# First unit's rows projected in place, contexts normalised by POOL, the first net ahead of the last turned context

## What was changed

The first unit's q and k rows are no longer fetched through DRAM. A second weight array, made on the host (`w_unit`, with each head's columns repeated three times), gives the rows straight from two projections; ACT rounds them, and DVE mixes high and low parts into slot 0. Six matmuls on pad values run on PE ahead of the first loads' landing. The loads of the stream and of constants move into the first and the last pass of the batch loop. A turned context is copied out of its bank by ACT; DVE only inverts the sums, and POOL multiplies and adds. In the expert block the first net goes ahead of the last turned context, whose copy moves behind the block's start.

```diff
-def normalise_context(dve, c, pair, wait_added, src):
-    for j, at in enumerate(V_COLUMN):
-        dve.reciprocal(c.inverse[:, j], turned[:, :, :, at + HEAD])
-    dve.drain()
...
-        last = dve.tensor_tensor(c.context[:, :, j], turned[:, :, :, at:at + HEAD], ... ALU.mult)
+def stage_context(act, c, pair, src, wait_ready):
+    act.wait_ge(c.turned, pair + 1)
+    if wait_ready:
+        act.wait_ge(c.ready, PAIR * pair)
+    turned = src[:].rearrange("p (n j c) -> p n j c", n=TILES * GROUP, j=PAIR)
+    act.copy(c.context_raw[:], turned[:, :, :, 0:HEAD + 1]).then_inc(c.staged, 1)
+def invert_context(dve, c, pair, wait_ready):
+    dve.wait_ge(c.staged, pair + 1)
...
+    dve.reciprocal(c.inverse[:], c.context_raw[:, :, :, HEAD]).then_inc(c.inverted, 1)
 def add_context(pool, c, stream, pair, b, second, wait_added=True):
+    pool.wait_ge(c.inverted, pair + 1)
...
+    for j in range(PAIR):
+        pool.tensor_tensor(c.context[:, :, j], ... ALU.mult).then_inc(c.ready, 1)
...
 # SyncE
-            load_slot(0)
             load_slot(1)
             load_slot(2)
-            for c in range(4):
-                ... load of a quarter of the stream
+                    if first:
+                        load_stream(g)          # in body, behind spread_shift
...
 # ACT
+            first_unit_high(0, ps_bank[0])
+            first_unit_high(1, ps_bank[1])
-            first_qk(0, c.ps_turned)
-            first_qk(1, ps_ctx)
+            first_qk(0, ps_k[1])
+            first_qk(1, ps_k[2])
...
 # DVE
+            def first_unit_rows(i, src, rows):
+                low = 1 + i
+                dve.wait_ge(unit_highs, i + 1)
+                dve.tensor_scalar(unit_part[:, i, :], unit_high[:, i, :].bitcast(F32), high_sign[:, low:low + 1],
+                                  pad_value[:, i:i + 1], ALU.mult, ALU.add).then_inc(unit_parts, 1)
+                dve.wait_ge(unit_parts, i + 1)
+                dve.scalar_tensor_tensor(rows[:, 0, :], src[:], row_kind[:, low:low + 1], unit_part[:, i, :],
+                                         ALU.mult, ALU.add).then_inc(unit_rows, 1)
...
-                        if at == CONTEXT_AFTER[1]:
-                            normalise_context(dve, c, 2 * b, not first, bank("context", 1))
+                        if at == CONTEXT_AFTER[1] + 2:
+                            invert_context(dve, c, 2 * b, not first)
...
 # PE, attention
                 if what == "context":
-                    pe.wait_ge(c.ready, 2 * b + n)
+                    pe.wait_ge(c.staged, 2 * b + n)
...
+            for n in range(6):
+                pe.matmul(ps_k[1 + n % 2][:], k_aug[:, 3, 0:P], q_aug[:, 3, :], start=True, stop=True)
             pe.wait_ge(xT_loaded, DMA)
+            pe.wait_ge(w_unit_loaded, DMA)
+            for i in range(2):
+                pe.matmul(ps_bank[i][:], w_unit_sb[:, i, :], xT_sb[:], start=True, stop=True
+                          ).then_inc(unit_projected, 1)
             pe.wait_ge(w_loaded, DMA)
...
+                if u == 0:
+                    pe.wait_ge(unit_rows, 2)
+                else:
+                    pe.wait_ge(slot_loaded[u], slot_loads(u, 1))
...
 # PE, experts: body, and ahead of it
                         gate_up(b, s, first)
+                    if s == 0 and first:
+                        turn_context(pe, c, ident, 2 * BATCHES - 1, 1, c.ps_turned)
-            turn_context(pe, c, ident, 2 * BATCHES - 1, 1, c.ps_turned)
             body(0, first=True)
```

More of the change, by code:

```diff
@@ L146, in q_head_tile, with slot_loads, build @@
     return (i + 2) % GROUP, i // GROUP % TILES
-def slot_loads(times):
-    return DMA * 2 * times
-def build(nc, x, xT, w_qkv, w_nets, w_downs, gate_wT, expert_bias, out):
+def slot_loads(g, units):
+    return DMA * 2 * (units - (g == 0))
+def build(nc, x, xT, w_qkv, w_unit, w_nets, w_downs, gate_wT, expert_bias, out):
     q_rows = nc.dram_tensor("q_rows", [HEADS, ROWS, SEQ], F32).ap()
@@ L176, in build @@
         c = ContextState(nc, whole)
-        attention(nc, r, c, stream, nets_high, nets_low, nets_down, downs_high, downs_low, ident, x_tiles, xT, w_qkv,
+        attention(nc, r, c, stream, nets_high, nets_low, nets_down, downs_high, downs_low, ident, x_tiles, xT, w_qkv, w_unit,
                   w_nets, w_downs, gate_wT, expert_bias, q_rows, k_rows, shift_rows)
@@ L247, in __init__ @@
         self.context_T = ctx.enter_context(nc.sbuf_tensor("context_T", [P, PAIR, SEQ], F32))
-        self.inverse = ctx.enter_context(nc.sbuf_tensor("inverse", [P, PAIR, TILES, GROUP], F32))
+        self.inverse = ctx.enter_context(nc.sbuf_tensor("inverse", [P, TILES * GROUP, PAIR], F32))
         self.context = ctx.enter_context(nc.sbuf_tensor("context", [P, TILES, PAIR, GROUP, HEAD], F32))
+        self.context_raw = ctx.enter_context(nc.sbuf_tensor("context_raw", [P, TILES * GROUP, PAIR, HEAD + 1], F32))
         self.ps_turned = ctx.enter_context(nc.psum_tensor("ps_turned", [P, SEQ], F32))
+        self.ps_sum = ctx.enter_context(nc.psum_tensor("ps_sum", [P, SEQ], F32))
         self.copied = ctx.enter_context(nc.semaphore("context_copied"))
         self.turned = ctx.enter_context(nc.semaphore("context_turned"))
+        self.staged = ctx.enter_context(nc.semaphore("context_staged"))
+        self.inverted = ctx.enter_context(nc.semaphore("context_inverted"))
         self.ready = ctx.enter_context(nc.semaphore("context_ready"))
@@ L261, in turn_context, with add_context @@
     last.then_inc(c.turned, 1)
-def normalise_context(dve, c, pair, wait_added, src):
-    turned = src[:].rearrange("p (t h c) -> p t h c", t=TILES, h=GROUP)
-    dve.wait_ge(c.turned, pair + 1)
-    for j, at in enumerate(V_COLUMN):
-        dve.reciprocal(c.inverse[:, j], turned[:, :, :, at + HEAD])
-    dve.drain()
-    if wait_added:
[L272 to L282, removed]
+def stage_context(act, c, pair, src, wait_ready):
[6 more added lines that the diff above has]
+    dve.wait_ge(c.staged, pair + 1)
+    if wait_ready:
+        dve.wait_ge(c.ready, PAIR * pair)
+    dve.reciprocal(c.inverse[:], c.context_raw[:, :, :, HEAD]).then_inc(c.inverted, 1)
+def add_context(pool, c, stream, pair, b, second, wait_added=True):
+    pool.wait_ge(c.inverted, pair + 1)
+    if wait_added:
+        pool.wait_ge(c.added, pair)
+    for j in range(PAIR):
+        pool.tensor_tensor(c.context[:, :, j],
+                           c.context_raw[:, :, j, 0:HEAD].rearrange("p (t h) e -> p t h e", t=TILES),
+                           c.inverse[:, :, j].rearrange("p (t h) -> p t h", t=TILES).unsqueeze(3)
+                           .to_broadcast([P, TILES, GROUP, HEAD]),
+                           ALU.mult).then_inc(c.ready, 1)
+    pool.wait_ge(c.ready, PAIR * (pair + 1))
     n = PAIR * GROUP * HEAD
@@ L439, in load_weights, with attention @@
                  ).then_inc(r.weights_loaded[i], DMA)
-def attention(nc, r, c, stream, nets_high, nets_low, nets_down, downs_high, downs_low, ident, x_tiles, xT, w_qkv,
+def attention(nc, r, c, stream, nets_high, nets_low, nets_down, downs_high, downs_low, ident, x_tiles, xT, w_qkv, w_unit,
               w_nets, w_downs, gate_wT, expert_bias, q_rows, k_rows, shift_rows):
@@ L460, in attention @@
         w_sb = sb("w_sb", [P, 3 * HIDDEN])
+        w_unit_sb = sb("w_unit_sb", [P, 2, P])
+        unit_high = sb("unit_high", [P, 2, SEQ], F32R)
+        unit_part = sb("unit_part", [P, 2, SEQ])
+        row_kind = sb("row_kind", [P, ROWS // HEAD])
+        high_sign = sb("high_sign", [P, ROWS // HEAD])
+        pad_value = sb("pad_value", [P, 2])
         qk_raw = sb("qk_raw", [P, 2, SEQ])
@@ L472, in attention @@
         ps_k = [psum(f"ps_k{i}", [P, SEQ]) for i in range(3)]
-        ps_ctx = psum("ps_ctx", [P, SEQ])
+        ps_ctx = c.ps_sum
         def bank(*use):
@@ L485, in attention @@
         w_loaded = sem("w_loaded")
+        w_unit_loaded = sem("w_unit_loaded")
+        row_kinds = sem("row_kinds")
+        row_signs = sem("row_signs")
+        unit_projected = sem("unit_projected")
+        unit_highs = sem("unit_highs")
+        unit_parts = sem("unit_parts")
+        unit_rows = sem("unit_rows")
         stream_loaded = sem("stream_loaded")
@@ L560, in spread_shift, with load_stream, load_consts @@
                                  ).then_inc(shift_loaded, DMA)
+            def load_stream(part):
+                n = BATCHES * TILES // GROUPS
+                sp.dma_start(stream[:, part * n:(part + 1) * n, :], x_tiles[:, part * n:(part + 1) * n, :]
+                             ).then_inc(stream_loaded, DMA)
+            def load_consts():
+                sp.dma_start(r.gate_w[:], gate_wT).then_inc(r.consts_loaded, DMA)
+                sp.dma_start(r.bias[:], expert_bias.unsqueeze(0).to_broadcast([P, EXPERTS])
+                             ).then_inc(r.consts_loaded, DMA)
+                sp.dma_start(nets_down[:].rearrange("p n d -> p (n d)"), w_downs).then_inc(r.downs_loaded, DMA)
             def body(b, first=False, last=False):
```

(72 more changed lines are left out.)

12 lines of the change are left out of this document (5 added, 7 removed).

## The program it belongs to

```python
# x: (8, 512, 128) f32; 16 heads of 8; w_qkv: (128, 384)
q, k, v = split_heads(x @ w_qkv)
probs = softmax(q @ k.T / sqrt(128))                    # per batch and head, 512 x 512
x = layernorm(x + merge_heads(probs @ v))
scores = sigmoid(x @ gate_w.T)
inds = top_k(scores + expert_bias, 8)
combine = 2.826 * selected / selected.sum()             # zero for experts not chosen
y = sum_e combine[e] * ((silu(x @ w_gate[e].T) * (x @ w_up[e].T)) @ w_down[e].T)
y = y + (silu(x @ shared_gate_w.T) * (x @ shared_up_w.T)) @ shared_down_w.T
return layernorm(x + y)
```

## Baseline

| what | value |
|---|---|
| time, median of 3 | 718.38 us (716.48 to 720.23) |
| the profiled execution: time, span | 717.01 us, 715.3 us |
| granted TensorE clock, mean | 0.965 |
| busy over the span: PE, DVE, ACT, POOL | 95%, 81%, 63%, 49% |
| busy from 210 to 260 us (attention): PE, DVE, ACT, POOL | 49.08, 47.26, 41.41, 18.59 us of 50 |
| maxima in that stage, DVE, each; x2 in one run | 682 ns; 1.28 us |

### Profiler output for the unedited kernel

One profiled execution on the slowest core, in us unless ns is written; L12 is line 12 of the kernel. 1 busy time (PEld: TensorE's weight loads), 2 busy tenths in 40 slices (PEclk: granted clock), 3 DMA queues, 4 the chain that ended last, 5 costly groups with the idle time before them and its releaser, 6 DMA issues. The chain is left out here.

```text
span 715.3 us, 13700 instructions
## 1 busy us (share of the span) xinstructions
PE 678.9 (95%) x3558; PEld 373.8 (52%) x3558; DVE 580.4 (81%) x1149; ACT 448.0 (63%) x843; POOL 348.0 (49%) x373
## 2 busy tenths in 40 slices
PE   3799999999999999999998899999999999999995
PEld 1343333433334334343322777777777777777773
DVE  1888998999999999999972577887879797978655
ACT  2058787888879888798886454545454544545431
POOL 3033252433424243252333666668676776676673
PEclk8569999999999999999999999999999999999998
DMA  5833241422514224142102305060513314050601
GB/s 180 256 110 88 84 141 52 138 73 83 157 47 139 86 59 154 54 149 68 49 4 109 129 2 237 0 252 0 198 53 120 131 46 205 15 236 0 251 1 29
DMA packets 34279, 74.89 MB, mean 105 GB/s; under 512 B 4144, under 2 KB 13488, under 8 KB 30032
## 3 DMA queue, kind: packets, MB, share of 16 engines
q1 hardware_dynamic: 33440, 72.38, 29.2%
q0 software_dynamic: 816, 2.23, 1.1%
HBM read 58.61 MB, written 15.99 MB: 104 GB/s over the span
## 5 line engine op out<-in xcount | busy, mean ns | idle before, releaser
L762 ACT ACTIVATE probs<-ps_k 128x512 f32<-128x512 f32 x500 | 262.7, 606 | 52.2 <-PE ps_k L868 47.5
L805 DVE TENSOR_REDUCE maxima<-ps_bank 128x1 f32<-128x512 f32 x384 | 245.3, 682 | 27.4 <-PE ps_bank L861 22.3
L1113 POOL TENSOR_TENSOR hidden<-gated,weights 128x512 f32<-128x512 f32 x128 | 189.1, 1493 | 93.1 <-DVE gated L1213 79.5
L1152 ACT ACTIVATE silu<-ps_gate 128x512 f32<-128x512 f32 x136 | 80.7, 599 | 134.8 <-PE ps_gate L1257 134.6
L861 PE MATMUL ps_bank<-k_aug,q_aug 32*128 32x512 f32 x384 | 147.6, 510 | 11.9 <-DMA q_aug<-q_rows 8.3
L868 PE MATMUL ps_k<-q_aug,k_aug 32*128 32x512 f32 x500 | 154.2, 488 | 3.8 <-ACT probs L762 2.2
L881 PE MATMUL ps_ctx<-probs,v_ones 128*32 128x512 f32 x1024 | 139.6, 618 | 0.8 <-ACT probs L762 0.8
L868 PEld LDWEIGHTS ps_k<-q_aug,k_aug 32*128 32x128 f32 x500 | 63.9, 184 | 124.7 <-ACT probs L762 107.7
L1213 DVE TENSOR_TENSOR gated<-silu,ps_up 128x512 f32<-128x512 f32 x128 | 85.6, 683 | 45.3 <-PE ps_up L1257 26.9
L625 POOL TENSOR_TENSOR shift<-shift_raw,ones 16x128 fp32r<-16x128 f32 x31 | 13.8, 445 | 180.6 <-ACT shift_raw L730 180.6
L805 DVE TENSOR_REDUCE maxima<-ps_turned 128x1 f32<-128x512 f32 x128 | 87.1, 680 | 3.0 <-PE ps_bank L861 1.7
(11 more groups left out here) (127 smaller groups left out, 824.0 us busy)
## 6 DMA issues: line engine op xcount, KB each, us to landing
weights<-combine_rows SPq DMA_DIRECT2D x32, 1024.0 KB, 7.6
k_aug<-k_rows SPq DMA_DIRECT2D x32, 256.0 KB, 2.7
q_aug<-q_rows SPq DMA_DIRECT2D x32, 256.0 KB, 2.9
q_rows<-qk_high SPq DMA_DIRECT2D x16, 256.0 KB, 2.9
k_rows<-qk_high SPq DMA_DIRECT2D x16, 256.0 KB, 3.5
net_raw<-w_nets POOLq DMA_DIRECT2D x17, 128.0 KB, 2.4
xT_sb<-xT SPq DMA_DIRECT2D x8, 256.0 KB, 2.8
q_rows<-qk_low SPq DMA_DIRECT2D x8, 256.0 KB, 3.1
```

The source lines that it names most:

```text
L762: act.activation(probs[:, t, h, :], score_slot(i, last)[:], ACT.Exp, scale=ATT_SCALE).then_inc(exp_done, 1)
L805: dve.tensor_reduce(maxima[:, parity, TILES * h + t:TILES * h + t + 1], bank("q", (i - UNIT * AHEAD) % SCORES)[:], AX_X, ALU.max).then_inc ...
L1113: pool.tensor_tensor(hidden[:, s % RING, :], gated[:, s % UP_RING, :], r.weights[:, e, :], ALU.mult).then_inc(hidden_done, 1)
L1152: act.activation(silu[:, s % UP_RING, :], ps_gate[s % 2][:], ACT.Silu).then_inc(silu_done, 1)
```

## On the chip

The kernel now needs 1.6% less time.

| | before | after |
|---|---|---|
| time, median | 717.43 us (716.14 to 720.23, 4 runs) | 705.64 us (704.75 to 708.06, 4 runs) |
| ratio, 95% interval | | 0.9837 (0.9802 to 0.9871) |
| the profiled execution: time, span, granted clock | 717.01 us, 715.3 us, 0.965 | 708.06 us, 706.4 us, 0.959 |

What follows compares the result with a forecast made beforehand. The prediction took DMA to hold PE at the start, then DVE's maxima to pace it, and DVE, with PE nearly full, to bound attention. Savings of 5.5 + 3 + 1 = 9.5 us off 718.4 gave 708.9 us; expected 708.5, between 702 and 713.

Steps and rivals of the forecast that it cites:

- three terms: Start of the kernel, contexts in attention, end of attention: 5.5 + 3 + 1 = 9.5 us saved.
- The start: Before the first exponential: rows made in place spare PE the trip through DRAM, 5.5 us saved net.
- The first score: Start, on PE: first score at 11 to 12.5 us, was 18.43, with projections at the row's 2.05 us pace or slower.
- two low parts: Start, on DVE: low parts at and inside the maxima cost about 1.3 us, as DVE also waits less.
- The fetch of the second unit's rows through DRAM: Start: slots of unit 1 still come through DRAM but are wanted only ten microseconds later; no cost counted.
- The contexts in attention: Attention: DVE drops 0.65 us at each of fifteen turned contexts; 3 us of it counted as saved.
- A third of 10 us: Attention: DVE's fifteen savings of 0.65 us make 10 us; with PE nearly full, a third counted, 3 us.
- The step to the experts: End of attention: PE idles 1.11 us behind ACT's 0.58 us copy; the copy leaves that path, 1 us saved.
- The rival of the forecast: Attention: ACT closes the loop with PE, copies cost 6 us and more, stream quarters 3 us; about 721 us; slower 0.02.

## Review

### Why the prediction was nearly right in sum, and where its steps missed

The forecast was 708.5 us (702 to 713), measured were 705.64 us, 11.8 us less than before, where 9.5 us had been summed up from three terms. **The main cause is the start: with the first unit's rows made in place the first score comes at 10.46 us and not at 18.43 us, and with this part alone the kernel took 708.34 us beside 716.98 (ratio 0.9882, 0.9834 to 0.9929).**

*The start, forecast as 5.5 us: mis-sized.* The mechanism held. PE waited for a trip of the rows through DRAM, 8.27 us idle before the first score, and nothing else; behind it DVE's maxima, 0.6 us apart, carried any gain on to the first exponential. That one came 7.66 us sooner (31.26 us, before 38.92). Two terms were off. The first score was put at 11 to 12.5 us, since the projections were costed at half the clock throughout; they took 3.06 us for the first two, and 1.88 us for the next two, at full clock. The six early matmuls have a small part in that: with them the clock is full at 5.0 to 7.2 us and the first maximum comes at 9.87 to 11.00 us in five executions, without them at 8.4 and 11.30 us, where before it came at 19.26. The projections bring the clock up on their own. And DVE was charged 1.3 us for two low parts; the first ends at 10.67 us, before there is a maximum to take, so only the second, 0.6 us, counts. The fetch of the second unit's rows through DRAM was rightly left out but for a little: PE shows one wait of 0.49 us for it at 20.20 us:

```profile
20.20 1.30 PE L928 MATMUL ps_bank<-k_aug,q_aug 32*128 32x512 f32 x2 [0.49 <-DMA q_aug<-q_rows]
```

*What the start gives back.* The forecast had no term for the clock behind the projections. In both executions TensorE's clock is at 1.2 GHz (a granted clock of 0.50) while DVE paces PE, and comes back to 2.4 GHz at 48.0 and 48.2 us. The first batch thus starts with 9 us at half the clock before and with 17 us after; by its 25th exponential the lead is 4.65 us, no longer 7.66. Two windows of after (length, busy time and count of PE, PEld, DVE, ACT and POOL, granted clock, DMA share, GB/s) show the rates of PE on either side, 29 matmuls in 6 us against 217 in 32 us:

```profile
42.00:48.00 6.00, 6.00 (x29) 1.56 (x22) 3.75 (x8) 3.12 (x7) 1.78 (x2) 0.50 0.62 201
48.00:80.00 32.00, 30.82 (x217) 12.02 (x216) 30.10 (x51) 27.35 (x56) 9.44 (x18) 1.00 0.39 119
```

When it comes back changes from one execution to the next. In a kernel with the same start and only POOL's split of the down weights moved two units ahead, the clock was full again at 39.1 us, 9.0 us behind the first exponential and not 17, with the same moved loads in the same windows:

```profile
39.00:42.00 3.00, 3.00 (x25) 0.98 (x28) 2.18 (x4) 2.62 (x6) 2.46 (x3) 0.98 0.82 251
42.00:48.00 6.00, 6.00 (x47) 2.84 (x51) 5.55 (x10) 5.24 (x12) 1.11 (x2) 1.00 0.59 188
```

PE makes 25 matmuls in the first window, 12 in the same window of after, at a DMA share of 0.82 (0.91 in after), and by the 25th exponential this kernel's lead over the one before is 8.85 us, as it was at the first (8.78). So the moved loads do not slow the first batch noticeably. Where no later stretch of half the clock falls into it, the first batch takes 45.77 us with 10.9 us at half the clock, 46.58 with 12.7 and 48.13 with 16.9. That the clock costs the 3 us is read from these executions; the attempt to hold the clock up with added matmuls failed (it stayed at half, and the kernel took 738.21 us), so what a first batch at full clock would save was not measured. The Trainium skill ("TensorE: Matmul & The Clock Gate", What's actually happening) says that the throttled state is the default and that activity releases it. The start of the trace agrees in part: behind the early matmuls and the first projections the clock is full at 7.2 us; but the same kernel with added matmuls, PE counted busy 97% of the time, was left at half for 58 us.

*The contexts in attention, forecast as 3 us: mis-sized.* A third of 10 us was taken by a guess. What each batch at full clock takes is the same in every trace: 43.2 us with DVE's normalising (before, and with the start alone), 42.4 us with POOL's. That is 0.4 us for each context. The 13 contexts of the first seven batches make 5.2 us, three fifths of the DVE time that was costed for them (0.65 us each, 8.5 us), and that was costed a little high, as the reciprocal that stays on DVE takes 0.34 us and not 0.25. ACT's copies of 0.43 us did not eat the gain. The time of this part alone was not resolved: 714.17 us beside 716.98, ratio 1.0002 (0.9955 to 1.0048), as six of its ten executions took 711.55 to 714.28 us and four, at mean clocks of 0.941 to 0.945, 722.33 to 723.6.

*The tail of attention: no great term of its own.* In the last batch a bank is freed by DVE's normalising, and that stood behind the choice of experts on DVE. The waits of PE from 370 to 392 us, of the kernel before, of the kernel with the start alone changed, and of after:

```profile
PE ps_bank L416 <- DVE context L274: 2.3, 1, 2.3
```

```profile
PE ps_bank L420 <- DVE context L278: 1.7, 1, 1.7
```

```profile
PE ps_bank L429 <- DVE combine L421: 1.2, 1, 1.2
```

With ACT freeing the bank, PE waits 1.2 us for the chosen experts themselves, not 1.7 or 2.3 us for a product behind them. The last batch takes 42.06 us in place of 43.19 (start alone changed; both with 3.4 us of half clock at 365 us): 1.1 us, of which 0.8 us is what every other batch gains from its contexts. Before, it was 44.62 us, with a second such stretch of clock.

*The step to the experts, forecast as a gain of 1 us: wrong, it became a loss of 1.1 us.* The idle PE was put down to ACT's copy, as that was the last row ahead of it, and the copy was the last in the kernel before (POOL's closing step ended at 391.94 us, the copy at 393.91). But all engines meet at the end of the block, and POOL has work there too: the split of the down weights, two instructions of 2.37 us, stands behind the last product of a context, which now waits for DVE's reciprocal and takes POOL 0.80 us more. The second part of the change, the products on POOL, made POOL the last. Its closing step ends 2.85 us after the last exponential (at 384.56 us, and the next block starts at 384.8), where it ended after 1.81 us with the start alone changed. With the contexts alone changed, and the copy left where it was, POOL's closing step ended at 388.24 us, behind the copy (387.74), and the 1.0 us was lost in full. The closing step of POOL, before and after (length in ns, start in us):

```profile
L444 POOLq DRAIN  x1: 3874/3874/3874, 388.1 to 388.1; - x1
```

```profile
L457 POOLq DRAIN  x1: 3879/3879/3879, 380.7 to 380.7; - x1
```

With the split moved two units ahead, the first expert matmul followed the last exponential after 2.22 us and not 3.28.

The third part, the new order, gained nothing. With the last context turned first again, as before, PE's idle time was the same (1.57 us beside 1.56), and the second expert batch began 0.15 us sooner after attention. What the new order saves ahead of the first `silu`, it loses in the first expert batch: from its first `silu` to that of the next batch go 38.1 us in all profiled executions with the new order but the one with added matmuls (38.5), and 37.3 us in all with the old one. That POOL's products for the last context, now behind the first nets, delay that batch is likely, but was not tried by itself.

*The sum, from the traces:* 7.7 us at the first exponential, less 3.0 us that the clock takes back by the 25th, 5.2 us from the contexts of seven batches, 1.1 us in the last batch, less 1.1 us at the step to the experts: 9.9 us. To this comes 1.4 us in the second batch, in which PE of the kernel before stands idle for the shift rows and after's does not (why is open): 11.3 us, where the medians say 11.8. Later stretches of half the clock stand beside this sum, and differ from one execution to the next: two of 6.8 us in the profiled execution of after cost 3.3 and 2.7 us (the length of their batches over 42.4 us), and those of 3.4 us in that of the kernel before 1.4 us each in the two places where they can be priced. That the forecast of 9.5 us came so near is in part luck: the start was put 2.2 us too low and the contexts at half of what they gained, the 3.0 us that the clock takes back and the 1.4 us of the second batch were in no term, and the step to the experts had the wrong sign.

*The rival of the forecast, slower at 721 us, fell:* ACT does not close the loop (42.4 us a batch with its copies, 43.2 us without), and the stream's quarters in the first batch show no cost on ACT or PE. Only POOL waits for them, once, 6.2 us at 78.48 us.

### What to carry to other kernels

Where a stage is paced by one engine from its first item on, the first item's latency moves all that follows (7.7 us here, of which a lower clock took 3.0 back): look at what the first one needs and make it without the trip through DRAM, even at the price of extra matmuls. Before taking a copy off the last place ahead of a block's end, list when every engine ends there, with the other parts of the change in place; the second latest sets what there is to gain. And work moved off a nearly full engine gains a part that only equal stretches at equal clock will show: count batches between the same instructions, not medians.

### What the runs showed of the hardware

- TensorE's clock falls to half for stretches in the midst of attention in some executions and not in others: none between 48.0 and 365.4 us with the start alone changed, two of 6.8 us in after, one of 23.9 us in the kernel whose last context is turned ahead of the first net again, where PE made 91 matmuls in 23 us, and 278 in 41 us just before:

```profile
114.00:155.00 41.00, 40.82 (x278) 16.37 (x270) 38.57 (x65) 35.91 (x73) 17.45 (x28) 1.00 0.32 105
156.00:179.00 23.00, 22.74 (x91) 6.01 (x90) 13.22 (x22) 12.61 (x25) 9.90 (x13) 0.50 0.26 81
```

  That one made two batches 8.8 us longer. PE counts as 99% busy on both sides, so the busy share gives no warning. The Trainium skill ("TensorE: Matmul & The Clock Gate", A second HAM failure mode: psum-queue depth-cycling) describes a kernel whose PE idles for very short times between groups of matmuls and whose clock swings for it. These scores cycle through banks in that way; no run here shows that this is the reason.
- The instruction that a block ends with can last longer than the work shown: POOL's last split is given as 380.71 to 383.08 us, its closing step ends at 384.56. The 1.48 us between them are the same in the kernel before (390.46 and 391.94) and with the start alone changed (382.42 and 383.90).
